# Layer 1 attention: the causal mask moved from matmuls on TensorE to selects on GpSimd

## The chip, the cores and the metric

The kernel runs on one core of a Trainium2 chip. The metric is the device time of one launch in microseconds, from the median of several runs. Beside it stands one profiled execution, from which all rows below come; its span is the time from its first to its last instruction.

The engines are PE (TensorE, with PEld for its weight loads), DVE (VectorE), ACT (ScalarE), POOL (GpSimd) and SP, which only issues DMAs here. Each has its own queue and works it off in order; they wait for each other through semaphores.

## The reference

The program is a four-layer transformer on an input of 8 sequences of 512 tokens with 128 features, each layer an attention and a feed-forward part. The change touches the attention of layer 1 alone:

```python
q, k, v = jnp.split(x @ w_qkv, [128, 160], axis=-1)      # 16 query heads, 4 key and value heads, 8 wide
q, k = _rope(_l2_qk_norm(q)), _rope(_l2_qk_norm(k))
k, v = jnp.repeat(k, 4, axis=2), jnp.repeat(v, 4, axis=2)
scores = jnp.einsum('bhqd,bhkd->bhqk', q, k) * scale
scores = jnp.where(causal, scores, -1e30)
out = jnp.einsum('bhqk,bhkd->bhqd', softmax(scores), v)
x = x + out.reshape(B, T, 128) @ w_o
```

So a key behind its query's position must get weight zero. The scores are small (normalised q and k), and the kernel takes the exponentials without subtracting a maximum.

## The kernel before, in words

`rope_attention` (L782) is one block of five engine programs that run over 11 steps, `s` from -3 to 8. Step s does the scores and values of sequence s, and the preparation of the sequences s+1, s+2 and s+3. A step has 20 places, `at` = 5 g + u: four groups g of four heads, five units u each.

- **One unit.** PE makes the scores of two halves of the array (L880), keys on partitions and queries along the row, into one of two PSUM buffers. Then four small matmuls (L890) add a large negative number to every score above the diagonal of the 128x128 blocks on the diagonal. ACT takes the exponential of the whole unit, 128x1024, into `pT` (L975). PE may write the scores of a unit when the exponential of the unit two before is done.
- **Values.** At units 1 to 4 of a group PE multiplies the exponentials of the group *before* with v (L912), for the key blocks j = 0, 1, 3, 2. Each waits for the exponential of its unit (1, 3, 3 and 4 of that group).
- **Other work on PE.** A table `ORDER` puts it at fixed places: "t" at 1 (transposes of the split q and k of sequence s+1, L935 and L937), "o" at 3, 8, 13 and 18 (transposes of the heads' results, L942), "p" at 5 (projections of s+2, L924), "a" at 10, "n" at 11 (transposes of the normalised x of s+3, L930), "y" at 15. All share the PSUM buffer `ps_w`: each waits until DVE has taken what the one before left there (`work_taken`).
- **DVE** follows the same places: it takes "t" into `q_turned` and `k_turned` (L1081), divides after each "o" (L1094, L1096), copies a group's values at u = 0 (L1089), takes "p" (L992). Between these it normalises and rotates q and k of s+2: squares at 6, sums at 7, three refinements at 8, 9 and 10, normalise at 12, rotate at 14 and 16. The last one (`rotated`, L1072 and L1073) writes `rot`.
- **POOL** does two things in a step: `normal_x` (s+3, L1158 to L1165), when DVE's statistics of place 4 are there, and `split` (s+2, L1178 to L1187), when `rotated` is there. The split cuts each fp32 number of q and k into three bf16 parts, in four pieces with a drain between them: cast, subtract, cast, subtract.
- **SP** loads the weights and tables at the start, and copies `q_turned` and `k_turned` into the stacked operands of the next sequence's scores, 24 DMAs for each sequence.

So a sequence goes from "p" through DVE's rotation, POOL's split and PE's "t" of the next step to the DMAs, and its scores start a step after that. Lines in the text are those of the kernel before.

Of the kernel before, what the change touches and what calls it, by code (L numbers as in the profile page):

```python
# [10 lines left out]
BF16 = mybir.dt.bfloat16  # L11
# [767 lines left out]
UNIT_QUERIES = ((3,), (3,), (2, 0), (2, 0), (1,))  # L779


def rope_attention(core, name, wqkv_in, wo_in, tables_in, masks_in, identb_in):  # L782

    nc = core.nc
    G, KV, PARTS = HEADS // 4, 4, 3
# [2 lines left out]
    PAIRS = HEADS // 2  # L788
    SCALE = float(1.0 / np.sqrt(np.float32(HD)))
    S = {n: core.sem(f"{name}_{n}") for n in (  # L790
        "loaded", "const_ready", "x_var", "xn_ready", "rotated", "split", "scores", "exp_done", "pv_done", "o_copied",
        "work_ready", "work_taken")}
    stacked = [core.sem(f"{name}_stacked{i}") for i in range(2)]

# [10 lines left out]
    with ExitStack() as ctx:  # L805
        sb = lambda n, s, dt=F32: core.sb(name + "_" + n, s, dt, ctx)
        wqkv, wo = sb("wqkv", [P, QKV]), sb("wo", [P, D])
        masks, identb = sb("masks", [P, 6, P], BF16), sb("identb", [P, P], BF16)
        QN, KN = TPB * QW, TPB * KW
        table, tmp = sb("table", [P, 2, (QN + KN) // 2]), sb("tmp", [P, 2, (QN + KN) // 2])  # L810
        qk, rot, rest = (sb(n, [P, QN + KN]) for n in ("qk", "rot", "rest"))
# [41 lines left out]
        @block.sync  # L853
        def _(sp):
            for dst, src in ((wqkv[:, :], wqkv_in), (table[:, :, :], tables_in), (identb[:, :], identb_in),
                             (masks[:, :, :], masks_in), (wo[:, :], wo_in)):
                sp.dma_start(dst, src).then_inc(S["loaded"], 16)
            for b in range(BATCH):
                sp.wait_ge(S["work_taken"], WORK["t", b, 0] + 1)
                if b >= 2:  # L860
                    sp.wait_ge(S["scores"], unit(b - 1, 0, 0))
                if b:
                    stack_queries(sp, b)
                stack_keys(sp, b)

        LOADED = 16 * 5
        STACKED = 16 * 24

        @block.tensor
        def _(pe):  # L870
            pe.wait_ge(S["loaded"], LOADED)

            def scores(b, g, u, par):
                i, pairs = b % 2, (2 * g, 2 * g + 1) if u == 4 else (2 * g + u % 2,)
                n = unit(b, g, u)
                items = [(p, j) for p in pairs for j in UNIT_KEYS[u]]
                for p, j in items:
                    _, at = key_at(p % 2, j)
                    w = BLK - j * P
                    pe.matmul(ps_s[:, n % 2, par, at:at + w], kT6[rows(par, 48), i, p // 4, j * P:(j + 1) * P],  # L880
                              qT6[rows(par, 48), i, p, j * P:BLK], start=(p, j) == items[0], stop=False,
                              skip_group_check=True)
                    yield
                blocks = ps_s[:, n % 2, par, :].rearrange("p (k c) -> p k c", c=P)
                blocks = blocks[:, 0:1, :] if u < 2 else blocks[:, 0::3, :] if u < 4 else blocks[:, 0::2, :]
                for half in range(2):
                    cut = slice(0, P) if half else slice(0, 64)
                    src = masks[rows(par, 64), 4 + half, cut]
                    src = src.rearrange("p (o c) -> p o c", o=1).to_broadcast([64, 1 if u < 2 else 2, cut.stop])
                    last = pe.matmul(blocks[:, :, cut], masks[rows(par, 64), half, :], src, start=False, stop=True,  # L890
                                     skip_group_check=True)
                    if half and par:
                        last.then_inc(S["scores"], 1)
                    yield

# [9 lines left out]
            def values(b, g, j):  # L905
                if j == 0:
                    if b * G + g >= 2:
                        pe.wait_ge(S["o_copied"], b * G + g - 1)
                pe.wait_ge(S["exp_done"], unit(b, g, {0: 1, 1: 3, 3: 3, 2: 4}[j]) + 1)
                for i in range(4):  # L910
                    u, at = key_at(i // 2, j)
                    last = pe.matmul(ps_o[32 * i:32 * i + 32, g % 2, j * P:BLK],  # L912
                                     vaug[:, b % 3, j, 2 * (i % 2) + g // 2, :],
                                     pT[:, g % 2, u, i % 2, at:at + BLK - j * P], start=(j == 0), stop=(j == 2))
                if j == 2:
                    last.then_inc(S["pv_done"], 1)
# [231 lines left out]
        @block.gpsimd  # L1148
        def _(pool):
            pool.memset(vaug[:, :, :, :, :], 0.0)  # L1150
            pool.drain()
            pool.memset(vaug[:, :, :, :, HD:HD + 1], 1.0)
            pool.drain()
            pool.sem_inc(S["const_ready"], 1)

            def normal_x(b):
                pool.wait_ge(S["x_var"], b + 1)
                pool.tensor_tensor(rstd[:, :], rstd[:, :], core.neghalf[:, 0:TPB], ALU.pow)  # L1158
                pool.drain()
# [9 lines left out]
            def split(b):  # L1169
                pool.wait_ge(S["rotated"], b + 1)  # L1170
                if b >= 1:
                    pool.wait_ge(S["work_ready"], WORK["t", b - 1, 0] + 1)
                by_tile = lambda a: (a[:, 0:QN].rearrange("p (t c) -> p t c", t=TPB),
                                     a[:, QN:QN + KN].rearrange("p (t c) -> p t c", t=TPB))
                srcs, left = by_tile(rot), by_tile(rest)
                part = lambda n: (q_part[:, n, :, :], k_part[:, :, n, :])
                for out, a in zip(part(0), srcs):
                    pool.tensor_copy(out, a)  # L1178
                pool.drain()
                for out, a, p in zip(left, srcs, part(0)):  # L1180
                    pool.tensor_tensor(out, a, p, ALU.subtract)
                pool.drain()
                for out, a in zip(part(1), left):
                    pool.tensor_copy(out, a)
                pool.drain()
                for out, a, p in zip(part(2), left, part(1)):
                    last = pool.tensor_tensor(out, a, p, ALU.subtract)  # L1187
                last.then_inc(S["split"], 1)

            for s in steps:  # L1190
                if live(s + 3):
                    normal_x(s + 3)
                if live(s + 2):
                    split(s + 2)


def layer1_attention(core, A):
    rope_attention(core, "l1a", A["L1_wqkv"], A["L1_wo"], A["c_rope"], A["c_half_masks"], A["c_masks"][2])


def alibi_attention(core, name, table_rows, wqkv_in, wo_in, q_rows_in, k_rows_in, masks_in, identb_in):
# [2237 lines left out]
```

## Time and profile before

| | |
|---|---|
| Median of 3 runs | 3763.57 us (3739.32, 3763.57, 3767.16) |
| The profiled execution, own time | 3742.77 us |
| its span | 3741.0 us |
| Layer 1 attention within the span | 1035 to 1324 us |
| Busy over the span: PE, DVE, ACT, POOL | 61%, 54%, 28%, 27% |

A row of a timeline gives start, duration, engine, line, operation, output <- input and how many were merged; in brackets how long the engine had been idle before it and what ended that. The clock column is the share of full speed that the TensorE clock was granted: 1.00 is 2.4 GHz and 0.50 is 1.2 GHz. The stage is one eleventh of the program: a step of 29 us within it is 0.8% of the whole.

### The profile page before, as it was taken

The page shows a single profiled execution, that of the slowest core. Times are in us where ns is not written, and L with a number is a line of the kernel's source. Part 1 is how long each engine was busy: PE and PEld are TensorE (multiplying, and loading weights), DVE is VectorE, ACT ScalarE, POOL GpSimd, SP SyncE. Part 2 cuts the span into 40 slices and gives each one's busy share as a digit, 9 for nine tenths or more (in the row PEclk, how much of TensorE's full clock was granted, in tenths as well). Part 3 has the DMA queues.
Part 4 walks back from the last instruction along what each step waited for, and adds up shares of the span by engine and source line. Part 5 has one row for each costly group of instructions (what it writes and reads, how often), then busy time and mean ns, then how long its engine had stood idle before and what let it go on. Part 6 is the DMA issues. An engine that isn't in the chain of part 4 may idle for free. (4 is left out here: it accounts for less than half of the span.)

```text
span 3741.0 us, 45268 instructions
## 1 busy us (share of the span) xinstructions
PE 2266.1 (61%) x14116; PEld 1358.3 (36%) x14124; DVE 2008.0 (54%) x4791; ACT 1046.3 (28%) x1648; POOL 999.4 (27%) x1296
## 2 busy tenths in 40 slices
PE   3564000872549947884299279631393888769997
PEld 2443000221324424673155179411271444423333
DVE  4665886445356451333255634253033667579997
ACT  3332000330126721331132045310120556612221
POOL 2000681010032116224400400012405442135555
PEclk8666555975769968997588555555695899889998
DMA  2001000000212201553100010000124232011110
GB/s 93 7 9 30 3 0 0 7 1 2 49 30 37 30 7 60 154 163 87 50 9 9 28 45 0 1 2 16 53 86 65 48 47 42 2 55 54 53 53 23
DMA packets 163001, 141.38 MB, mean 38 GB/s; under 512 B 83703, under 2 KB 144808, under 8 KB 161032
## 3 DMA queue, kind: packets, MB, share of 16 engines
q1 hardware_dynamic: 138152, 95.71, 10.9%
q0 software_dynamic: 14528, 41.26, 3.8%
q10 hardware_dynamic: 10176, 2.62, 0.5%
q8 instruction: 74, 1.21, 0.1%
q14 instruction: 71, 0.58, 0.1%
HBM read 88.53 MB, written 31.79 MB: 32 GB/s over the span
## 5 line engine op out<-in xcount | busy, mean ns | idle before, releaser
L2137 PE MATMUL l0o_ps_d<-l0a_qT_all,l0o_land 128*128 (+1 forms) x56 | 22.8, 407 | 303.8 <-DMA l0o_temp<-L_temp 303.8
L667 POOL TENSOR_TENSOR l3f_act<-l3f_half,l3f_gate 128x512 f32<-128x512 f32 x128 | 162.5, 1269 | 159.5 <-DVE l3f_half L640 99.3
L1444 ACT ACTIVATE l3a_pT<-l3a_ps_s 128x1024 f32<-128x1024 f32 x160 | 163.2, 1025 | 117.7 <-PE l3a_ps_s L1330 117.2
L975 ACT ACTIVATE l1a_pT<-l1a_ps_s 128x1024 f32<-128x1024 f32 x160 | 161.6, 1024 | 68.6 <-PE l1a_ps_s L890 67.6
L1316 PE MATMUL l3a_ps_m<-l3a_kT,l3a_qT 57*128 57x384 bf16 (+3 forms) x512 | 130.1, 324 | 63.0 <-DMA l3a_qT<-l3a_mT 23.7
L575 PE MATMUL l3f_ps_y<-l3f_act,l3f_w 128*128 128x512 f32 x256 | 144.1, 645 | 33.8 <-POOL l3f_act L667 33.8
L601 ACT ACTIVATE l3f_gate<-l3f_g 128x512 f32<-128x512 f32 x128 | 80.7, 630 | 280.9 <-DVE l3f_up L636 271.3
L640 DVE SCALAR_TENSOR_TENSOR l3f_half<-l3f_up,l3f_g 128x512 f32<-128x512 f32 x128 | 151.6, 1184 | 11.8
L3214 DVE SCALAR_TENSOR_TENSOR l1f_act<-l1f_ps_u,l1f_w,l1f_gate 128x256 f32<-128x256 f32 x132 | 60.1, 481 | 171.2 <-ACT l1f_gate L3183 171.1
L585 PE MATMUL l3f_ps_g<-xT,l3f_w 128*128 128x512 f32 x256 | 135.7, 612 | 12.0 <-DMA l3f_b<-L_b 9.9
L586 PE MATMUL l3f_ps_u<-xT,l3f_w 128*128 128x512 f32 x256 | 133.4, 603 | 0.0
L2137 PEld LDWEIGHTS l0o_ps_d<-l0a_qT_all,l0o_land 128*128 128x128 bf16 x64 | 6.1, 97 | 343.3 <-DMA l0o_temp<-L_temp 303.6
L1343 PE MATMUL l3a_ps_s<-l3a_qT,l3a_kT 60*128 60x128 bf16 (+3 forms) x512 | 120.7, 311 | 0.4 <-DMA l3a_qT<-l3a_mT 0.3
L1531 DVE TENSOR_REDUCE l3a_negm<-l3a_ps_m 128x1 f32<-128x512 f32 x128 | 82.3, 684 | 71.6 <-PE l3a_ps_m L1330 71.0
L2029 POOL TENSOR_SCALAR l0v_scaled<-l0v_m,l0v_rinv 128x13 f32<-128x13 f32 x60 | 19.4, 323 | 365.4 <-DVEq L2010 360.0
L3218 DVE TENSOR_TENSOR l2f_act<-l2f_ps_u,l2f_gate 128x384 f32<-128x384 f32 (+1 forms) x64 | 31.4, 491 | 152.9 <-ACT l2f_gate L3183 152.9
L3134 PE MATMUL l1f_ps_g<-l1f_xsT,l1f_w 128*128 128x256 f32 x264 | 85.2, 405 | 44.2 <-DVE l1f_act L3214 40.8
L2549 PE MATMUL l2r_ps_a<-l2r_kq,l2r_sdiag 128*128 128x64 f32 x256 | 58.4, 423 | 88.3 <-ACTq L2586 88.3
L634 DVE TENSOR_SCALAR l3f_g<-l3f_ps_g,l3f_b 128x512 f32<-128x512 f32 x128 | 94.9, 741 | 14.2 <-PE l3f_ps_u L586 13.4
L1330 PE MATMUL l3a_ps_m<-l3a_masks 64*128 64x128 bf16 (+2 forms) x640 | 100.1, 242 | 0.0
L2310 PE MATMUL l2p_ps<-xT,l2p_w_taps 128*128 (+2 forms) x192 | 90.1, 615 | 13.3 <-DVE l2p_w_taps L2385 13.3
L1388 PE MATMUL l3a_ps_o<-l3a_pT,l3a_vaug 128*32 128x512 f32 (+3 forms) x1024 | 97.3, 454 | 0.7 <-issue 0.5
(694 smaller groups left out, 6315.2 us busy)
## 6 DMA issues: line engine op xcount, KB each, us to landing
l3f_wb<-l3f_rows_dram SPq DMA_DIRECT2D x8, 2048.0 KB
l2f_w<-L_w SPq DMA_DIRECT2D x8, 768.0 KB
l3a_kT<-l3a_part SPq DMA_DIRECT2D x96, 64.0 KB
table_x<-zeros SPq DMA_DIRECT2D x1, 5632.0 KB
l1f_xs<-table_x SPq DMA_DIRECT2D x44, 128.0 KB
table_y<-l1f_y SPq DMA_DIRECT2D x44, 128.0 KB, 1.8
l1a_qT<-l1a_q_turned SPq DMA_DIRECT2D x84, 64.0 KB
l3a_qT<-l3a_part SPq DMA_DIRECT2D x84, 64.0 KB
```

Source lines behind the costliest of these rows:

```text
L575: pe.matmul(ps_y[:, u % 2, :], w2[:, k, c, :], act_out[:, s % 2, :], start=(c == 0), stop=(c == C - 1)).then_inc(down_done, 1)
L585: pe.matmul(ps_g[:, s % 2, :], w1[:, k, c, :], xb, start=True, stop=True)
L586: pe.matmul(ps_u[:, s % 2, :], w1[:, k, C + c, :], xb, start=True, stop=True)\
L634: dve.tensor_scalar(g_sb[:, s % 2, :], ps_g[:, s % 2, :], b1[:, k, c:c + 1], 7.0, ALU.add, ALU.min)
L640: dve.scalar_tensor_tensor(out=half[:, s % 2, :], in0=up[:, s % 2, :], scalar=-6.0, in1=g_sb[:, s % 2, :], op0=ALU.max, op1=ALU.mult)\
L667: pool.tensor_tensor(act_out[:, s % 2, :], half[:, s % 2, :], gate[:, s % 2, :], ALU.mult)\
L975: act.activation(pT[:, g % 2, u, :, :], ps_s[:, n % 2, :, :], ACT.Exp, scale=SCALE)\
L1316: pe.matmul(ps_m[:, par, at:at + w], qT6[rows(par, k), i, p, t * P:(t + 1) * P], kT6[rows(par, k), i, p, 0:w], start=(at, p) == items[0][0 ...
L1330: last = pe.matmul(blocks[:, :, cut], masks[rows(par, 64), half, :], src, start=False, stop=True, skip_group_check=True)
L1343: pe.matmul(ps_s[:, n % 2, par, at:at + w], kT6[rows(par, 60), i, p, j * P:(j + 1) * P], qT6[rows(par, 60), i, p, j * P:BLK], start=(p, j) ...
L1388: last = pe.matmul(ps_o[32 * i:32 * i + 32, j * P:BLK], vaug[:, b % 2, j, h, :], pT[:, g % 2, u, i % 2, at:at + BLK - j * P], start=(j == ...
L1444: act.activation(pT[:, g % 2, u, :, :], ps_s[:, n % 2, :, :], ACT.Exp, scale=SCALE)\
```

## The change

The four mask matmuls of each unit go, with the table they read and its load. POOL zeroes the upper triangles in `pT` after the exponential instead: a new function `mask(b, g, u)` waits for the exponential of the unit and runs one `affine_select` on 2x128 elements of each partition for each diagonal block (one block in units 0 and 1, two in units 2, 3 and 4: 32 selects in a step). The values now wait for a new semaphore, `masked`, where they waited for `exp_done`. POOL's program follows the places of a step: after the mask of each unit comes, at 6, `normal_x`, and at 16, 17, 18 and 19 one of the four pieces of the split.

```diff
-                             (masks[:, :, :], masks_in), (wo[:, :], wo_in)):
+                             (wo[:, :], wo_in)):
...
                 for p, j in items:
-                    pe.matmul(ps_s[:, n % 2, par, at:at + w], kT6[rows(par, 48), i, p // 4, j * P:(j + 1) * P],
-                              qT6[rows(par, 48), i, p, j * P:BLK], start=(p, j) == items[0], stop=False,
-                              skip_group_check=True)
-                    yield
-                blocks = ps_s[:, n % 2, par, :].rearrange("p (k c) -> p k c", c=P)
...
-                    last = pe.matmul(blocks[:, :, cut], masks[rows(par, 64), half, :], src, start=False, stop=True,
-                                     skip_group_check=True)
-                    if half and par:
+                    last = pe.matmul(ps_s[:, n % 2, par, at:at + w], kT6[rows(par, 48), i, p // 4, j * P:(j + 1) * P],
+                                     qT6[rows(par, 48), i, p, j * P:BLK], start=True, stop=True)
+                    if par and (p, j) == items[-1]:
                         last.then_inc(S["scores"], 1)
...
-                pe.wait_ge(S["exp_done"], unit(b, g, {0: 1, 1: 3, 3: 3, 2: 4}[j]) + 1)
+                pe.wait_ge(S["masked"], unit(b, g, {0: 1, 1: 3, 3: 3, 2: 4}[j]) + 1)
...
+            def mask(b, g, u):
+                pool.wait_ge(S["exp_done"], unit(b, g, u) + 1)
+                for at in ((0,), (0,), (0, 384), (0, 384), (0, 256))[u]:
+                    block = pT[:, g % 2, u, :, at:at + P]
+                    last = pool.affine_select(out=block, in_=block, compare_op=ALU.is_ge, fill=0.0, base=0,
+                                              pattern=[[0, 2], [1, P]], channel_multiplier=-1)
+                last.then_inc(S["masked"], 1)
...
             for s in steps:
-                if live(s + 3):
-                    normal_x(s + 3)
-                if live(s + 2):
-                    split(s + 2)
+                for g in range(G):
+                    for u in range(5):
+                        if live(s):
+                            mask(s, g, u)
+                        at = 5 * g + u
+                        if at == 6 and live(s + 3):
+                            normal_x(s + 3)
+                        if at >= 16 and live(s + 2):
+                            split(s + 2, at - 16)
```

On POOL, from the end of `normal_x` to the end of the split, in a step that does everything, before:

```order
L1165 TENSOR_SCALAR l1a_xn<-x,l1a_rstd,l1a_shift 128x128 x4
L1178 CAST l1a_q_part<-l1a_rot 128x512
L1178 CAST l1a_k_part<-l1a_rot 128x4x32
L1181 TENSOR_TENSOR l1a_rest<-l1a_rot,l1a_q_part 128x512
L1181 TENSOR_TENSOR l1a_rest<-l1a_rot,l1a_k_part 128x128
L1184 CAST l1a_q_part<-l1a_rest 128x512
L1184 CAST l1a_k_part<-l1a_rest 128x4x32
L1187 TENSOR_TENSOR l1a_q_part<-l1a_rest,l1a_q_part 128x512
L1187 TENSOR_TENSOR l1a_k_part<-l1a_rest,l1a_k_part 128x4x32
```

and with the change, where the lines of the split are 1179, 1183, 1187 and 1191:

```order
L1164 AFFINE_SELECT l1a_pT<-l1a_pT 128x2x128 x16
L1179 CAST l1a_q_part<-l1a_rot 128x512
L1179 CAST l1a_k_part<-l1a_rot 128x4x32
L1164 AFFINE_SELECT l1a_pT<-l1a_pT 128x2x128 x2
L1183 TENSOR_TENSOR l1a_rest<-l1a_rot,l1a_q_part 128x512
L1183 TENSOR_TENSOR l1a_rest<-l1a_rot,l1a_k_part 128x128
L1164 AFFINE_SELECT l1a_pT<-l1a_pT 128x2x128 x2
L1187 CAST l1a_q_part<-l1a_rest 128x512
L1187 CAST l1a_k_part<-l1a_rest 128x4x32
L1164 AFFINE_SELECT l1a_pT<-l1a_pT 128x2x128 x2
L1191 TENSOR_TENSOR l1a_q_part<-l1a_rest,l1a_q_part 128x512
L1191 TENSOR_TENSOR l1a_k_part<-l1a_rest,l1a_k_part 128x4x32
```

Sixteen selects now stand between `normal_x` and the split, and two between each pair of its pieces; ten more stand ahead of `normal_x`.

On PE, from the end of "t" at place 1 to "o" at place 3, before:

```order
L937 MATMUL l1a_ps_w<-l1a_identb,l1a_k_part 96x128
L880 MATMUL l1a_ps_s<-l1a_qT,l1a_kT 128x384 x2
L880 MATMUL l1a_ps_s<-l1a_qT,l1a_kT 128x128 x2
L890 MATMUL l1a_ps_s<-l1a_masks 128x2x64 x2
L890 MATMUL l1a_ps_s<-l1a_masks 128x2x128 x2
L912 MATMUL l1a_ps_o<-l1a_pT,l1a_vaug 32x384 x4
L880 MATMUL l1a_ps_s<-l1a_qT,l1a_kT 128x384 x2
L880 MATMUL l1a_ps_s<-l1a_qT,l1a_kT 128x128 x2
L890 MATMUL l1a_ps_s<-l1a_masks 128x2x64 x2
L890 MATMUL l1a_ps_s<-l1a_masks 128x2x128 x2
L912 MATMUL l1a_ps_o<-l1a_pT,l1a_vaug 32x128 x4
L942 MATMUL l1a_ps_w<-ident,l1a_oT 128x128 x4
```

and with the change:

```order
L927 MATMUL l1a_ps_w<-l1a_identb,l1a_k_part 96x128
L880 MATMUL l1a_ps_s<-l1a_qT,l1a_kT 128x384 x2
L880 MATMUL l1a_ps_s<-l1a_qT,l1a_kT 128x128 x2
L902 MATMUL l1a_ps_o<-l1a_pT,l1a_vaug 32x384 x4
L880 MATMUL l1a_ps_s<-l1a_qT,l1a_kT 128x384 x2
L880 MATMUL l1a_ps_s<-l1a_qT,l1a_kT 128x128 x2
L902 MATMUL l1a_ps_o<-l1a_pT,l1a_vaug 32x128 x4
L932 MATMUL l1a_ps_w<-ident,l1a_oT 128x128 x4
```

Two units lie between "t" and "o", and each has lost its four mask matmuls; nothing else moved.

## Rows read from the trace of the kernel before

**Rows 1.** Table by stretch: length, busy (instructions) PE, PEld, DVE, ACT, POOL, clock, DMA

```profile
1170.00:1200.00 30.00, 28.29 (x340) 14.13 (x337) 21.08 (x67) 21.29 (x22) 8.38 (x14) 1.00 0.24 35
```

**Rows 2.** Waits, 1108 to 1267 us: engine, line, awaited: total us, times, longest

```profile
POOL l1a_q_part L1178 <- DVE l1a_rot L1073: 93.1, 6, 23.2
PE l1a_ps_w L935 <- POOL l1a_k_part L1187: 6.3, 6, 1.6
```

**Rows 3.** Timeline, from the split through "t" to the first division

```profile
1203.13 0.61 POOL L1178 CAST l1a_q_part<-l1a_rot 128x512 bf16<-128x512 f32 x1 [13.66 <-DVE l1a_rot L1073]
...
1207.92 0.43 POOL L1187 TENSOR_TENSOR l1a_k_part<-l1a_rest,l1a_k_part 128x128 bf16<-128x128 f32 x1
1208.46 0.18 PEld L935 LDWEIGHTS l1a_ps_w<-l1a_identb,l1a_q_part 128*128 128x128 bf16 x3 [1.75 <-issue]
...
1211.60 0.66 PE L942 MATMUL l1a_ps_w<-ident,l1a_oT 128*128 128x128 f32 x4
1212.29 0.26 DVE L1094 RECIPROCAL l1a_rden<-l1a_ps_w 128x16 f32<-128x16 f32 x1 [1.42 <-PE l1a_ps_w L942]
```

**Rows 4.** Timeline of DVE one step earlier, and its stretch's row (length, busy, clock)

```profile
1183.31 0.26 DVE L1094 RECIPROCAL l1a_rden<-l1a_ps_w 128x16 f32<-128x16 f32 x1 [1.43 <-PE l1a_ps_w L942]
1186.27 0.89 DVE L992 COPY l1a_qk<-l1a_ps_w 128x512 f32<-128x512 f32 x2 [0.20 <-PE l1a_ps_w L924]
...
1183.31:1203.07 19.76, 17.53 (x58) 1.00 0.36 51
```

**Rows 5.** Timeline of PE's weight loads in one unit

```profile
1187.75 0.15 PEld L890 LDWEIGHTS l1a_ps_s<-l1a_masks 64*128 64x128 bf16 x4
1188.06 0.16 PEld L912 LDWEIGHTS l1a_ps_o<-l1a_pT,l1a_vaug 128*32 128x32 f32 x8 [0.16 <-issue]
```

**Rows 6.** Lines L2839 and L1178: count, min/median/max ns, first and last start, forms

```profile
L2839 POOL TENSOR_SCALAR_AFFINE_SELECT l1f_place_before<-l1f_place_ones x1: 294/294/294, 1373.0 to 1373.0; 128x128 f32<-128x128 f32 x1
L1178 POOL CAST l1a_q_part<-l1a_rot x8: 611/611/612, 1065.2 to 1260.7; 128x512 bf16<-128x512 f32 x8
L1178 POOL CAST l1a_k_part<-l1a_rot x8: 296/297/298, 1065.8 to 1261.3; 128x128 bf16<-128x128 f32 x8
```

**Rows 7.** Timeline: POOL's normal_x of one step, PE's "n" and "o" of place 18

```profile
1185.56 1.01 POOL L1158 TENSOR_TENSOR l1a_rstd<-l1a_rstd,neghalf 128x4 f32<-128x4 f32 x1 [6.20 <-DVE l1a_shift L1010]
1187.09 2.38 POOL L1165 TENSOR_SCALAR l1a_xn<-x,l1a_rstd,l1a_shift 128x128 f32<-128x128 f32 x4 [0.17 <-issue]
1194.51 0.66 PE L930 MATMUL l1a_ps_w<-ident,l1a_xn 128*128 128x128 f32 x4 [0.70 <-DVE l1a_aT L1102]
1203.88 0.66 PE L942 MATMUL l1a_ps_w<-ident,l1a_oT 128*128 128x128 f32 x4
```

**Rows 8.** PE: a wait in layer 3, clock by stretch (length, busy, clock), a transpose

```profile
3020.46 0.60 PE L1316 MATMUL l3a_ps_m<-l3a_kT,l3a_qT 57*128 57x512 bf16 x1 [4.61 <-DMA l3a_qT<-l3a_mT]
3016.00:3020.00 4.00, 0.00 (x0) 0.87 0.57 87
3020.00:3024.00 4.00, 3.54 (x22) 0.50 0.57 96
3024.00:3028.00 4.00, 4.00 (x44) 0.77 0.37 66
...
1119.94:1121.54 1.60, 0.00 (x1) 1.00 0.00 0
1044.84 1.09 PE L930 MATMUL l1a_ps_w<-ident,l1a_xn 128*128 128x128 f32 x4 [11.49 <-POOL l1a_xn L1165]
```

**Rows 9.** Timeline of ACT at place 4 of step 6 and at the last unit

```profile
1270.35 4.11 ACT L975 ACTIVATE l1a_pT<-l1a_ps_s 128x1024 f32<-128x1024 f32 x4 [0.41 <-PE l1a_ps_s L890]
1313.40 1.02 ACT L975 ACTIVATE l1a_pT<-l1a_ps_s 128x1024 f32<-128x1024 f32 x1 [0.41 <-PE l1a_ps_s L890]
```

**Rows 10.** Timeline: one refinement step of DVE beside POOL, and with POOL idle

```profile
1055.69 0.39 DVE L1037 TENSOR_TENSOR l1a_step<-l1a_root 128x80 f32<-128x80 f32 x1
1191.20 0.23 DVE L1037 TENSOR_TENSOR l1a_step<-l1a_root 128x80 f32<-128x80 f32 x1
```

More of the change, by code:

```diff
@@ L779, with rope_attention @@
 UNIT_QUERIES = ((3,), (3,), (2, 0), (2, 0), (1,))
-def rope_attention(core, name, wqkv_in, wo_in, tables_in, masks_in, identb_in):
+def rope_attention(core, name, wqkv_in, wo_in, tables_in, identb_in):
     nc = core.nc
@@ L790, in rope_attention @@
     S = {n: core.sem(f"{name}_{n}") for n in (
-        "loaded", "const_ready", "x_var", "xn_ready", "rotated", "split", "scores", "exp_done", "pv_done", "o_copied",
+        "loaded", "const_ready", "x_var", "xn_ready", "rotated", "split", "scores", "exp_done", "masked", "pv_done", "o_copied",
         "work_ready", "work_taken")}
@@ L807, in rope_attention @@
         wqkv, wo = sb("wqkv", [P, QKV]), sb("wo", [P, D])
-        masks, identb = sb("masks", [P, 6, P], BF16), sb("identb", [P, P], BF16)
+        identb = sb("identb", [P, P], BF16)
         QN, KN = TPB * QW, TPB * KW
@@ L864, in _ @@
                 stack_keys(sp, b)
-        LOADED = 16 * 5
+        LOADED = 16 * 4
         STACKED = 16 * 24
@@ L879, in scores @@
                     w = BLK - j * P
-                    pe.matmul(ps_s[:, n % 2, par, at:at + w], kT6[rows(par, 48), i, p // 4, j * P:(j + 1) * P],
-                              qT6[rows(par, 48), i, p, j * P:BLK], start=(p, j) == items[0], stop=False,
-                              skip_group_check=True)
-                    yield
-                blocks = ps_s[:, n % 2, par, :].rearrange("p (k c) -> p k c", c=P)
[L885 to L889, printed above, removed]
-                    last = pe.matmul(blocks[:, :, cut], masks[rows(par, 64), half, :], src, start=False, stop=True,
-                                     skip_group_check=True)
-                    if half and par:
+                    last = pe.matmul(ps_s[:, n % 2, par, at:at + w], kT6[rows(par, 48), i, p // 4, j * P:(j + 1) * P],
+                                     qT6[rows(par, 48), i, p, j * P:BLK], start=True, stop=True)
+                    if par and (p, j) == items[-1]:
                         last.then_inc(S["scores"], 1)
@@ L1167, in normal_x @@
                 last.then_inc(S["xn_ready"], 1)
[L1169 to L1188, printed above, removed]
@@ new lines, in _, with split @@
+            by_tile = lambda a: (a[:, 0:QN].rearrange("p (t c) -> p t c", t=TPB),
+                                 a[:, QN:QN + KN].rearrange("p (t c) -> p t c", t=TPB))
+            srcs, left = by_tile(rot), by_tile(rest)
+            part = lambda n: (q_part[:, n, :, :], k_part[:, :, n, :])
+            def split(b, n):
+                if n == 0:
+                    pool.wait_ge(S["rotated"], b + 1)
+                    if b >= 1:
+                        pool.wait_ge(S["work_ready"], WORK["t", b - 1, 0] + 1)
+                    for out, a in zip(part(0), srcs):
+                        pool.tensor_copy(out, a)
+                    pool.drain()
+                if n == 1:
+                    for out, a, p in zip(left, srcs, part(0)):
+                        pool.tensor_tensor(out, a, p, ALU.subtract)
+                    pool.drain()
+                if n == 2:
+                    for out, a in zip(part(1), left):
+                        pool.tensor_copy(out, a)
+                    pool.drain()
+                if n == 3:
+                    for out, a, p in zip(part(2), left, part(1)):
+                        last = pool.tensor_tensor(out, a, p, ALU.subtract)
+                    last.then_inc(S["split"], 1)
@@ L1197, in layer1_attention @@
+            for s in steps:
+                for g in range(G):
[7 more added lines that the diff above has]
+                            split(s + 2, at - 16)
 def layer1_attention(core, A):
-    rope_attention(core, "l1a", A["L1_wqkv"], A["L1_wo"], A["c_rope"], A["c_half_masks"], A["c_masks"][2])
+    rope_attention(core, "l1a", A["L1_wqkv"], A["L1_wo"], A["c_rope"], A["c_masks"][2])
```

## The prediction

> **What bounds the stage now.** I read the table by stretch first. In 30 us of layer 1's attention PE is busy 28.3, ACT 21.3, DVE 21.1 and POOL 8.4, at full clock [rows 1]. That looks like a stage bound by PE, where taking matmuls away pays. The waits say otherwise. In six steps POOL waits 93 us for DVE's rotation, but behind that PE's "t" waits each time for the last piece of POOL's split [rows 2]. So I followed one round in the timelines, from "t" to "t":
>
> - The split runs from 1203.13 to 1208.35 (1207.92 + 0.43), 5.22 us without a break, right behind the rotation, which ends at 1203.07; "t" starts at 1208.46, after PE stood 1.75 us [rows 3].
> - From the start of "t" to DVE's first division are 3.83 us (1208.46 to 1212.29): "t" itself, two units, and "o" of place 3, for which DVE waits [rows 3].
> - From that division to the end of the rotation DVE needs 19.76 us, with 17.5 us busy in 58 instructions. The rest is the 0.20 us wait for "p" and the small gaps of its drains; no other wait for PE is flagged [rows 4].
>
> 3.83 + 19.76 + 0.06 + 5.22 + 0.11 = 28.98 us, which is the step. So the loop is closed by DVE and POOL. PE stands in it with 3.83 us only, and all it does elsewhere, most mask matmuls too, runs beside DVE. Steps 6 and 7 have nothing to rotate, and there PE and ACT alone set the pace.
>
> **The change part by part.**
>
> *Mask matmuls removed.* In one unit the weights of the first mask matmul load at 1187.75 and those of the values at 1188.06: 0.31 us of PE for a unit [rows 5]. On the loop lie the two units between "t" and "o": 0.62 us. "p" comes earlier too, so DVE's 0.20 us wait goes: together -0.82 us a step. The other 18 units of a step give 5.6 us of PE time that nobody waits for. The load of the mask table goes at the entry; I take nothing for it.
>
> *Price of a select.* The trace has selects on 128x128 f32 only: 294 ns. A cast on POOL takes 297 ns for 128 elements and 611 for 512, so 0.82 ns for each further one [rows 6]; a select on 256 would be 0.29 + 128 x 0.82 ns = 0.40 us. The bounds are 0.29 (size costs nothing) and 0.59 (two selects of 128). I take 0.40, the slope of the nearest operation. Two in a row, with the 0.05 us by which neighbours overlap and the hand-over of a wait, come to 0.82 us.
>
> *Throughput of POOL.* 32 selects, 12.5 us, and the split's 5.2 and `normal_x`'s 3.9 (1185.56 to 1189.47 [rows 7]) are 21.6 us in a step of some 31: POOL does not become the bound by its load, and at 0.59 us (28 us) just not.
>
> *Waits of the values.* `masked` stands in for `exp_done`, four or five units before the values need it at places 1, 3 and 4, and four at place 2, with about 2 us left after the exponential. Queued on POOL in front of a select can be `normal_x`: it now starts after the mask of place 6 instead of at 1185.56, and keeps the selects of places 7 and 8 back by 3.9 us. They are covered: the values that need them come at place 12, behind "n", which waits for DVE until 1194.51 [rows 7]. `normal_x` itself ends about 3 us before that, so "n" is not later either. If this cover were gone it would cost 1 to 2 us a step.
>
> *The split in four pieces.* This stands on the loop. Between the first piece, which starts with the rotation's end, and the last stand the masks of places 17, 18 and 19, two selects each. PE and ACT run ahead of DVE here: "o" of place 18 waits only for DVE's division buffer, and that is free 0.9 us before the rotation's end. So these three exponentials are mostly done when POOL reaches them, and POOL goes through without a break: 5.22 + 3 x 0.82 = 7.7 us instead of 5.2. That is +2.46 us for each step whose split somebody waits for: those of steps 0 to 5, awaited in steps 1 to 6.
>
> *PE's stall and its clock.* PE's part from "o" of place 18 to "t" took 1203.88 to about 1207.6 [rows 7]; 0.6 us shorter and starting some 1.6 us earlier, it ends 2 to 3 us behind the rotation, and the split 7.7. So PE stands still for about 4.8 us before each "t", where it stood 1.75 before. The trace has the same in layer 3: after a wait of 4.61 us the clock, 1.00 before, was down at 0.50 in the first 4 us of work (1.2 GHz), and came back within the next 4; a stand of 1.6 us left it at 1.00 [rows 8]. Four transposes as in "o" take 1.09 us at the low level and 0.66 at the high one [rows 8, 3], a ratio of 1.65. The work from "t" to the division, 3.83 - 0.62 = 3.21 us, is just what falls into the slow time: 5.30 us, +2.09 in each of steps 1 to 6.
>
> *DVE and POOL at one port.* A refinement of 128x80 on DVE took 0.39 us beside POOL's `normal_x` and 0.23 without it [rows 10]. DVE spends about 7 of the 19.76 us on operations with two SBUF operands, and some 24 selects fall into that time, so about nine meet one; half of these hitting DVE at 0.1 us each gives 0.4 us a step. Bounds: nothing, and 1.7 us (each meeting costs DVE half a select). The Trainium skill, SBUF — State Buffer, section "Who interferes with whom", says that a VectorE instruction with two SBUF inputs and a GpSimd instruction that reads SBUF exclude each other for the whole instruction, whichever came first. The two refinement rows agree that DVE can be the loser; by the rule taken at its worst the step would get the 1.7 us.
>
> **Sum.** The round from "t" of step 0 to that of step 1 has the shorter PE part and the longer split, no slow clock: -0.82 + 2.46 + 0.4 = +2.04. The five rounds up to "t" of step 6 have it all: -0.82 + 2.09 + 2.46 + 0.4 = +4.13, so +20.7. Steps 6 and 7: from place 4 of step 6 to the last unit 35 units take 43.05 us (1270.35 to 1313.40), while four exponentials in a row take 4.11 [rows 9]; without masks ACT is the pacer, 35 x 1.03 = 36.0, and 0.5 us for what "y" and "a" still hold up: -6.6, against the slow "t" of step 6, +2.09 - 0.62 = +1.5. The values after the last exponential wait for one more mask, which PE's other values cover. In all 2.04 + 20.7 - 5.1 = **+17.6 us**. Against the profiled execution, 3742.77 us with 1.8 us around its span, that is 3760 us. The four times of this kernel lie in two pairs, 3739 and 3743, 3764 and 3767; into which pair a median of three falls is open, so I put the sum on the middle of the runs, 3753: **3771 us**.
>
> **Rivals.**
>
> - *PE sets the pace after all* (faster). If DVE's 19.76 us were stretched by PE in waits that the view does not flag, each step would lose up to 20 x 0.31 = 6.2 us, six rounds 37 and the last steps 7: 3709 us. For it speaks PE's 28.3 of 30 us; against it the unflagged stretch of DVE, and that "n" on PE waits for DVE (0.70 us [rows 7]). It would decide once more than about 4.1 us of the stretch were such waits. 0.07.
> - *The clock holds.* The stall stays short enough, or falls otherwise, and the 2.09 us of six steps go: +17.6 - 12.5 = +5, 3758 us. For it speaks that 1.6 us did nothing; against it the wait of 4.61 us, shorter than the 4.8 expected here. 0.2.
> - *The open prices at their upper ends* (slower). Selects of 0.59 us: six in the split +1.15; the port +1.3; the low clock lasting through "p", which then ends some 1.4 us after DVE is ready for it: +3.85 in six rounds, +23, 3794 us. Each end alone is possible, all together not likely. 0.18.
> - My forecast: 0.55, on its own 3748 to 3786, from the two pairs of runs and the bounds of the select.
>
> **How the numbers follow.** The clock's case and mine fill the range from the lower pair (3741 + 5, less 4 for selects of 0.29) up to the upper pair with my sum (3765 + 18) and most of the dear case: 3742 to 3795, leaving out the fast case and the end of the dear one, under 2 in 10. One per cent, 38 us, is about what a measurement of this kernel can tell from no change. Faster by that (below 3726) needs the first rival: 0.05. Slower (above 3801) needs the dear ends on top of the upper pair: 0.05. Within 1%: 0.90.
>
> **What would show it.** In the changed kernel a step from "t" to "t" should take about 33 us where it took 28.98, and steps 6 and 7 about 21 each. POOL's split should take 7.7 us from the first cast to the last subtraction; a select 0.40 us. PE should stand 4 to 5 us before "t", waiting for POOL's last `k_part`, and the granted clock should show 0.5 after it; 1.00 throughout would speak for the second rival. DVE should still be without flagged waits from the first division to the rotation, in 19.5 to 20.5 us. If ACT runs back to back through the middle steps, or DVE waits for PE in them, the loop was read wrong. I am wrong too if the values wait for `masked` for more than tenths of a microsecond.

## The result, and the profile after

The changed kernel is slower by 0.67%: the means of 20 runs of each kernel are 3780.25 us after and 3755.21 us before, a ratio of 1.0067 with a 95% interval of 1.0051 to 1.0083, so 19 to 31 us. The medians are 3783.42 us (3762.35 to 3791.34) and 3762.63 us (3736.56 to 3767.38); they differ by 20.8 us only, since the runs of the kernel before lie in two groups, 3737 to 3751 us and 3762 to 3767 us.

The two profiled executions differ by more: spans of 3782.6 and 3741.0 us. Layer 1's attention accounts for 25.9 us of that. It ends (first statistics of the feed-forward part) at 1350.46 us where it ended at 1324.50, with the first "t" at 1070.62 and 1070.54. What is left arose in layer 2, from 1845.47 to 2158.55 us before and from 1871.33 to 2203.17 after (18.8 us longer, of which some were given back later); the kernels are alike there, and in a second execution of the changed kernel the same stretch took 312.7 us, as before. Over the ten traces of this document it takes 312.7 to 319.0 us in seven and 331.9 to 337.9 us in three; why is open. So I compare stages, from the first "t" to the end of layer 1's attention: **253.96 us before, 279.84 after**. The difference, 25.9 us, is about that of the means, 25.0. (The attention's 289 us are a thirteenth of the span, not an eleventh.)

One round of the changed kernel, a timeline in the columns of [rows 3], from the split through "t" to the first division:

```profile
1150.94 0.61 POOL L1179 CAST l1a_q_part<-l1a_rot 128x512 bf16<-128x512 f32 x1 [1.86 <-DVE l1a_rot L1063]
...
1151.92 0.77 POOL L1164 TENSOR_SCALAR_AFFINE_SELECT l1a_pT<-l1a_pT 128x256 f32<-128x256 f32 x2
1152.66 1.17 POOL L1183 TENSOR_TENSOR l1a_rest<-l1a_rot,l1a_q_part 128x512 f32<-128x512 f32 x1
...
1157.87 0.43 POOL L1191 TENSOR_TENSOR l1a_k_part<-l1a_rest,l1a_k_part 128x128 bf16<-128x128 f32 x1
...
1158.44 0.48 PE L925 MATMUL l1a_ps_w<-l1a_identb,l1a_q_part 128*128 128x128 bf16 x3 [4.71 <-POOL l1a_k_part L1191]
...
1163.81 0.26 DVE L1084 RECIPROCAL l1a_rden<-l1a_ps_w 128x16 f32<-128x16 f32 x1 [2.18 <-PE l1a_ps_w L932]
```

The split takes 7.36 us (1150.94 to 1158.30), the select pairs standing in it without a gap. PE's matmuls stand idle for 4.71 us before "t" (I call this time PE's stand, and go by the matmuls for it below), and from "t" to the division it is 5.40 us instead of 3.83. The granted clock of that stretch, and DVE's stretch that follows, by the table by stretch (length, busy, clock); the first two rows are PE's of two rounds, the third is DVE's and answers [rows 4], the last has the columns of [rows 1]:

```profile
1158.41:1163.80 5.39, 5.36 (x46) 0.59 0.07 19
1226.02:1232.10 6.08, 6.05 (x46) 0.50 0.09 25
1163.81:1184.57 20.76, 18.74 (x58) 1.00 0.33 44
1160.00:1190.00 30.00, 25.07 (x235) 9.58 (x233) 21.27 (x63) 20.07 (x20) 18.20 (x41) 0.95 0.24 34
```

The waits between 1115 and 1300 us answer [rows 2], and the count of the selects (min/median/max ns) answers [rows 6]:

```profile
PE l1a_ps_w L925 <- POOL l1a_k_part L1191: 26.2, 6, 4.9
POOL l1a_q_part L1179 <- DVE l1a_rot L1063: 11.3, 6, 2.7
PEld l1a_ps_o L902 <- POOL l1a_pT L1164: 2.0, 5, 0.4
L1164 POOL TENSOR_SCALAR_AFFINE_SELECT l1a_pT<-l1a_pT x256: 401/406/953, 1093.2 to 1341.3; 128x256 f32<-128x256 f32 x128
```

PE waits for the split 26.2 us instead of 6.3, six times in both. For a select itself the values waited 2.0 us in all. A select that meets nobody takes 0.406 us.

Where the 25.9 us are, by the same reading of every round (durations in us; "t" to "t" is a round, six of them carry a longer split):

| part | before | after | sum of the differences |
|---|---|---|---|
| split, six rounds | 5.20 to 5.22 | 7.34 to 7.36 | +12.8 |
| "t" to the first division, six times | 3.83 | 5.18, 5.39, 5.61, 6.08, 6.09, 5.01 | +10.4 |
| the same in the round before these (a longer path there) | 18.90 | 19.71 | +0.8 |
| first division to the rotation's end, six times | 4.27, then 19.15 to 19.98 | 4.69, then 20.76 three times, 23.02, 19.68 | +7.0 |
| behind the last such division | 54.65 | 49.52 | -5.1 |

A steady round has gone from 28.98 us to between 33.5 and 33.9 us, one round to 36.64.

### The profile page after: what moved, and what is told of

It reads as the page before. It is cut to its first block and busy times, and to the rows that moved or that the text cites. A ratio compares the mean times of both kernels' runs of the same rounds, so it can differ in the third digit from the quotient of the medians.

```text
span 3782.6 us, 44243 instructions
## 1 busy us (share of the span) xinstructions
PE 2278.6 (60%) x13476; PEld 1350.0 (36%) x13484; DVE 2016.4 (53%) x4791; ACT 1044.1 (28%) x1648; POOL 1097.9 (29%) x1552
## 5 line engine op out<-in xcount | busy, mean ns | idle before, releaser
L667 POOL TENSOR_TENSOR l3f_act<-l3f_half,l3f_gate 128x512 f32<-128x512 f32 x128 | 162.2, 1267 | 159.7 <-DVE l3f_half L640 99.4
L1164 POOL TENSOR_SCALAR_AFFINE_SELECT l1a_pT<-l1a_pT 128x256 f32<-128x256 f32 x256 | 104.1, 430 | 89.3 <-ACT l1a_pT L965 86.6
L2319 PE MATMUL l2p_ps<-xT,l2p_w_taps 128*128 (+2 forms) x192 | 102.1, 683 | 14.5 <-DVE l2p_w_taps L2394 14.5
L902 PE MATMUL l1a_ps_o<-l1a_pT,l1a_vaug 128*32 128x512 f32 (+3 forms) x1024 | 101.2, 471 | 0.0
```

What stands on the lines that cost most here:

```text
L667: pool.tensor_tensor(act_out[:, s % 2, :], half[:, s % 2, :], gate[:, s % 2, :], ALU.mult)\
L1164: last = pool.affine_select(out=block, in_=block, compare_op=ALU.is_ge, fill=0.0, base=0, pattern=[[0, 2], [1, P]], channel_multiplier=-1)
L2319: last = pe.matmul(ps[:, s, j:SEQ], w_taps[:, s, j, :], core.xT[:, bass.ds(b * SEQ, SEQ - j)], start=(j == 0), stop=(j == 3))
```

## The experiments

All stages below go from the first "t" to the end of layer 1's attention. The lengths of the rounds repeat within hundredths from round to round, so they tell more than the ratios, whose intervals are about 0.25% wide on either side (9 us).

| kernel | steady round | "t" to division | division to rotation | split | last "t" to end | stage | ratio to before (95%) |
|---|---|---|---|---|---|---|---|
| before | 28.98 | 3.83 | 19.76 | 5.22 | 58.48 | 253.96 | |
| changed | 33.69 | 5.39 | 20.76 | 7.35 | 54.53 | 279.84 | 1.0067 (1.0051 to 1.0083) |
| split whole | 31.13 | 4.95 | 20.78 | 5.22 | 52.26 | 260.41 | 1.0005 (0.998 to 1.003) |
| no masks | 29.87, 28.39 | 4.99, 3.50 | 19.50 | 5.21 | 54.49 | 252.92 | 1.0001 (0.9977 to 1.0025) |
| PE kept at work | 31.71 | 3.48 | 20.76 | 7.35 | 53.12 | 267.38 | 1.0029 (1.0003 to 1.0055) |
| whole and at work | 29.67 | 3.59 | 20.75 | 5.21 | 52.30 | 253.44 | 1.0004 (0.9978 to 1.0029) |
| late split alone | 33.70, 32.58 | 6.40, 5.29 | 19.75 | 7.36 | 58.53 | 276.67 | 1.0067 (1.004 to 1.0093) |
| selects at 2 and 3 | 28.63 | 3.49 | 19.74 | 5.22 | 52.22 | 245.86 | 0.9994 (0.9962 to 1.0026) |
| selects at 2 to 4 | 28.50 | 3.49 | 19.60 | 5.22 | 53.23 | 246.40 | 0.9967 (0.9942 to 0.9992) |

**The split whole.** Does it matter that the selects stand between the pieces?

```diff
-                        if at >= 16 and live(s + 2):
-                            split(s + 2, at - 16)
+                        if at == 16 and live(s + 2):
+                            for n in range(4):
+                                split(s + 2, n)
```

> The changed kernel, but all four pieces of the split right behind the mask of place 16, the masks of places 17 to 19 after them. Theory (the six selects in the split cost POOL 2.13 us a round on the loop): the split takes 5.2 us again, PE's stand before "t" shrinks from 5.6 to about 3.4 us. Whether the clock falls after 3.4 us is open: if it holds, the round is 28.98 - 0.62 + 1.0 = 29.4 us and layer 1's attention ends about 3 us earlier than before the change; if it falls, 31.6 us and about 10 us later. Rival (the pieces are not to blame, the selects load POOL too much wherever they stand): the round stays above 33 us and the stage some 25 us longer than before the change.

Timeline of one round, and in a second fence PE's stretch from "t" to the division (length, busy, clock):

```profile
1179.32 0.61 POOL L1179 CAST l1a_q_part<-l1a_rot 128x512 bf16<-128x512 f32 x1 [1.85 <-DVE l1a_rot L1063]
...
1184.10 0.43 POOL L1191 TENSOR_TENSOR l1a_k_part<-l1a_rest,l1a_k_part 128x128 bf16<-128x128 f32 x1
1184.47 0.77 POOL L1164 TENSOR_SCALAR_AFFINE_SELECT l1a_pT<-l1a_pT 128x256 f32<-128x256 f32 x2
...
1184.67 0.33 PE L925 MATMUL l1a_ps_w<-l1a_identb,l1a_q_part 128*128 128x128 bf16 x3 [2.55 <-POOL l1a_k_part L1191]
```

```profile
1184.64:1189.59 4.95, 4.92 (x46) 0.66 0.10 28
```

The split is back at 5.21 us (1179.32 to 1184.53) and the round is 2.6 us shorter than in the changed kernel; the values waited at most 0.4 us for the selects kept back. The clock still fell, after a stand of 2.55 us, and came back sooner (a mean of 0.66 over the stretch, where the two rounds above had 0.59 and 0.50). The stage is 6.5 us longer than before the change, where I expected 10. The rival, by which the whole loss stays wherever the selects stand, is out; what stays is DVE's stretch of 20.78 us.

**No masks at all.** What is the PE part worth by itself? This kernel leaves out the masking, so it computes something else; its split is whole, as in the experiment above.

```diff
-                        if live(s):
-                            mask(s, g, u)
...
-                pe.wait_ge(S["masked"], unit(b, g, {0: 1, 1: 3, 3: 3, 2: 4}[j]) + 1)
+                pe.wait_ge(S["exp_done"], unit(b, g, {0: 1, 1: 3, 3: 3, 2: 4}[j]) + 1)
```

> Leaves out the masking altogether: no mask matmuls, no selects, values wait for the exponential; the split is whole. This measures what taking the mask matmuls from PE is worth by itself. Theory (loop of DVE and POOL, PE with two units on it): DVE from the first division to the rotation about 19.5 us, round 28.98 - 0.62 - 0.3 = 28.1 us if the clock holds and 30.2 if it falls after a stand of some 3.4 us; the tail from the last "t" 52 to 53 us where it was 58.5; the stage 12 us shorter than before the change, or level with it. Rival (PE sets the pace): round 23 us, the stage 40 us shorter.

PE's stretch from "t" to the division in three rounds and DVE's stretch of the middle one, and from the timeline PE's wait ahead of the last:

```profile
1150.80:1155.79 4.99, 4.96 (x46) 0.66 0.11 30
1180.67:1184.17 3.50, 3.47 (x46) 1.00 0.00 0
1209.06:1214.02 4.96, 4.93 (x46) 0.66 0.11 30
1184.17:1203.67 19.50, 17.48 (x58) 1.00 0.36 52
```

```profile
1209.09 0.33 PE L925 MATMUL l1a_ps_w<-l1a_identb,l1a_q_part 128*128 128x128 bf16 x3 [1.93 <-POOL l1a_k_part L1191]
```

With all 80 mask matmuls of a step gone and no price paid on GpSimd, the round falls from 28.98 to 28.39 us at best. PE does not set the pace; the rival with a round of 23 us is out. What PE gives is 0.33 us from "t" to the division and 0.26 in DVE's stretch. And even here the clock took it back: it fell at five of the six "t" from the third on, once after a stand of 2.75 us and four times after 1.92 or 1.93 us, and each round that began so was longer than before.

**PE kept at work.** Is the clock the reason that "t" to the division is longer?

```diff
                 if what == "t":
+                    if b >= 1:
+                        for n in range(64):
+                            pe.transpose(turned[:, n % 12 * P:(n % 12 + 1) * P], identb[:, :], identb[:, :])
                     pe.wait_ge(S["split"], b + 1)
```

> The changed kernel, with 64 transposes of the identity on PE ahead of every "t" but the first, written where "t" writes afterwards; they need about 3.5 us and fill PE's stand. Theory (the stand lowers the clock): the granted clock stays at 1.00 from the second round on, from "t" to the division 3.2 us where the changed kernel took 5.2 to 6.1, the round 31.5 us where it took 33.5 to 33.9 and no round of 36.6; the stage some 15 us shorter than in the changed kernel, 10 us longer than before the change. Rival (the work behind "t" is late because the values wait for the masks, not because of the clock): the round stays at 33.5 to 33.9 us.

The timeline of PE ahead of one "t", and the stretch behind it:

```profile
1185.48 3.75 PE L924 MATMUL l1a_ps_w<-l1a_identb 128*128 128x128 bf16 x64
...
1190.15 0.34 PE L928 MATMUL l1a_ps_w<-l1a_identb,l1a_q_part 128*128 128x128 bf16 x3 [0.93 <-POOL l1a_k_part L1194]
```

```profile
1190.15:1193.63 3.48, 3.48 (x46) 1.00 0.00 0
```

The 64 transposes shorten PE's stand to 0.93 us, the clock stays at full level (2.4 GHz) at every "t" from the third on, and 3.48 us instead of 5.4 follow, though the same masks are waited for as in the changed kernel. So work that computes nothing saves 2.0 us a round. The waits for masks are not it. The stage came out 267.4 us; 4.04 us of that are the transposes ahead of the second "t" (round 26.43 instead of 22.39), where nothing hides them.

**Both together.** The split whole, and 36 transposes from the third "t" on.

```diff
+                    if b >= 2:
+                        for n in range(36):
+                            pe.transpose(turned[:, n % 12 * P:(n % 12 + 1) * P], identb[:, :], identb[:, :])
```

> The changed kernel with the split whole right behind the mask of place 16 and, from the third "t" on, 36 transposes of the identity on PE ahead of "t". Theory (three separate losses: the selects in the split 2.13 us a round, the low clock 1.5 and more, DVE and GpSimd at one port 1.3): with two of them taken away the third alone stays. Clock at 1.00, from "t" to the division 3.5 us, DVE 20.75 us, split 5.22, the round 29.65 us; the last part 52.3 us; from the first "t" to the stage's end 251 to 252 us where the kernel before took 254.0 and the changed one 279.8. Rival (the stands of 2.5 us are not what lowered the clock in the whole split): the clock still falls, the round stays at 31.1.

PE's stretch from "t" to the division, and DVE's behind it:

```profile
1150.19:1153.79 3.60, 3.54 (x46) 1.00 0.03 5
1153.79:1174.53 20.74, 18.71 (x58) 1.00 0.28 48
```

The round is 29.67 us as expected: two losses are gone, and the third, DVE's stretch, stays at 20.74. The stage is 253.44 us (in the last round the transposes ended late and cost 1.5 us), so level with the kernel before: DVE's longer stretch eats what the last two steps gain.

**The late split alone.** The kernel before, mask matmuls and all, and only six selects on an unused tile between the pieces.

```diff
+            def hold():
+                for n in range(2):
+                    pool.affine_select(out=idle[:, n, :, :], in_=idle[:, n, :, :], compare_op=ALU.is_ge, fill=0.0,
+                                       base=0, pattern=[[0, 2], [1, P]], channel_multiplier=-1)
...
                 pool.drain()
+                if b >= 2:
+                    hold()
```

> The kernel before with all its mask matmuls, and only six selects on an unused tile between the pieces of GpSimd's split (from the third sequence on). Theory (the later end of the split costs its 2.13 us on the loop and, by the longer stand of PE, the clock too): split 7.35 us; PE's matmuls stand 0.87 + 2.13 = 3.0 us before "t", the clock falls for 3.4 us and "t" to the division takes 5.3 us instead of 3.83; the round 32.6 us, the stage 20 us longer; DVE unchanged at 19.76. Rival (with the mask matmuls kept, PE is busy enough and the clock holds): round 31.1 us, the stage 12 us longer. Second rival (the split is not on the loop): round 28.98.

PE's first matmul of one "t" with its wait, and PE's stretch from "t" to the division in two other rounds:

```profile
1189.28 0.48 PE L936 MATMUL l1a_ps_w<-l1a_identb,l1a_q_part 128*128 128x128 bf16 x3 [3.01 <-POOL l1a_k_part L1200]
```

```profile
1122.97:1128.26 5.29, 5.26 (x54) 0.68 0.12 32
1155.55:1161.95 6.40, 6.37 (x54) 0.54 0.12 29
```

The stage is 22.7 us longer, nearly the whole loss of the change, from 2.14 us a round of GpSimd time. Most of the rest of the price is the clock: a stand of 3.01 us (0.87 + 2.14; 3.7 and 3.4 in the first and the last) was enough in each of the six rounds, with the mask matmuls still on PE. DVE's stretch is as before the change (19.74 to 19.75 where it was 19.75 or 19.76), but for one round with 20.13 instead of 19.98. The rival, by which PE's mask matmuls keep the clock up, is out for a stand of this length; with shorter ones it was not tried. I had expected 5.3 us from "t" to the division throughout; in two rounds it was 6.4 and 6.6, the clock having fallen earlier and come back later.

**The changed kernel again**, for the round of 36.64 us.

> The changed kernel once more, for the lengths of its rounds: the theory expects 33.5 to 33.9 us in rounds where the low clock ends before "p", and 36 to 37 us in a round where it lasts through "p" and DVE waits for it. If the 36.6 us of one round of its first trace came from something else, it is not with a clock that stays low for more than 10 us.

The rounds were 33.48, 33.74, 33.91, 36.63 and 33.29 us (33.48, 33.69, 33.91, 36.64 and 33.28 the first time). In the long one of the first execution:

```profile
1234.09 2.93 PE L914 MATMUL l1a_ps_w<-l1a_wqkv,xT 128*128 128x192 f32 x8
...
1237.05 0.89 DVE L982 COPY l1a_qk<-l1a_ps_w 128x512 f32<-128x512 f32 x2 [1.94 <-PE l1a_ps_w L914]
```

DVE waited 1.94 us for "p". The same "p" in the round from 1158.41, and the clock (the column of 0.50) while "p" ran in the long one:

```profile
1164.92 1.57 PE L914 MATMUL l1a_ps_w<-l1a_wqkv,xT 128*128 128x192 f32 x8
...
1234.09:1237.02 2.93, 2.93 (x12) 2.49 (x10) 1.02 (x3) 1.02 (x1) 0.81 (x3) 0.50 0.57 67
```

So "p" took 2.93 us at the low clock, where it takes 1.57 at the high one; the clock was at 0.50 from before "t" until 11.9 us after its start. It is the same round both times; why the clock stays low for longer in just that one is open.

**Selects where no split waits.** The kernel before, with selects only at places 2 and 3 of each step and in steps 6 and 7.

```diff
+        by_pool = lambda n: n >= unit(BATCH - 2, 0, 0) or n % 20 in (2, 3)
...
+                if by_pool(n):
+                    return
...
             for s in steps:
+                for n in range(20):
+                    if live(s) and by_pool(unit(s, 0, 0) + n):
+                        mask(s, n // 5, n % 5)
```

> The kernel before, with the masks as selects on GpSimd only where no split waits behind them: at places 2 and 3 of every step (the two units between "t" and the division) and in all of steps 6 and 7; elsewhere the mask matmuls stay. Theory: split 5.22 and DVE 19.8 us as before, PE's stand under 2 us and the clock at 1.00, from "t" to the division 3.2 us, the round 28.36 us; the last part from the last "t" 53 us instead of 58.5; the stage 9 to 10 us shorter than before the change, a ratio of 0.9975. Rival (values that wait for a select cost what PE saves): round 28.9 us or more, ratio 1.000 or above.

The round is 28.63 us and the last part 52.22, 6.3 us shorter; the stage is 8.1 us shorter, where I expected 9 to 10. "t" to the division is 3.49 us, not 3.2. Where the other 0.3 us are, the timelines of PE show, first place 2 in this kernel and then in the kernel before:

```profile
1151.00 0.39 PE L883 MATMUL l1a_ps_s<-l1a_qT,l1a_kT 48*128 48x384 bf16 x4
1151.33 0.85 PE L923 MATMUL l1a_ps_o<-l1a_pT,l1a_vaug 128*32 128x384 f32 x8
```

```profile
1151.51 0.39 PE L880 MATMUL l1a_ps_s<-l1a_qT,l1a_kT 48*128 48x384 bf16 x4
1151.74 0.33 PE L890 MATMUL l1a_ps_s<-l1a_masks 64*128 64x128 bf16 x4
1152.00 0.85 PE L912 MATMUL l1a_ps_o<-l1a_pT,l1a_vaug 128*32 128x384 f32 x8
```

From the scores to the values it is 0.33 us without masks and 0.49 with them: a unit is 0.16 us shorter, not 0.31. The row of the mask matmuls begins 0.16 us before that of the scores ends.

**A step further**, place 4 as well (one number added to the rule above).

> The kernel before, with selects on GpSimd at places 2, 3 and 4 of every step and in all of steps 6 and 7, mask matmuls elsewhere. Theory: as with places 2 and 3 alone (round 28.64 us, last part 52.2), and "p" 0.16 us earlier, so that most of DVE's 0.20 us wait for it goes: round 28.5 us, from the first "t" to the stage's end 245 us, 9 us less than before the change, ratio 0.9976. Rival (selects of place 4 keep normal_x back or meet DVE's refinements): round 28.64 or more.

PE's wait ahead of one "t", and the stretches of PE and DVE behind it:

```profile
1149.09 0.33 PE L946 MATMUL l1a_ps_w<-l1a_identb,l1a_q_part 128*128 128x128 bf16 x3 [0.87 <-POOL l1a_k_part L1207]
```

```profile
1149.06:1152.55 3.49, 3.46 (x46) 1.00 0.00 0
1152.55:1172.16 19.61, 17.59 (x58) 1.00 0.37 52
```

The round is 28.50 us: "p" comes earlier and DVE's stretch is 0.14 us shorter. PE's stand is 0.87 us as before, the clock at full level, and the split 5.22 us. The ratio is 0.9967 (0.9942 to 0.9992), so this version is faster than the changed kernel and, by an interval that just leaves out 1, than the kernel before. By the trace its stage is 7.6 us shorter (0.20%), which lies in the interval; I expected 9. The last part is 1.0 us longer than with places 2 and 3, since its last projection "y" ran at the low clock (2.08 us instead of 1.16); the variant with places 2 and 3 has the same stage within 0.6 us, but its ratio, 0.9994, does not tell it from no change.

## Why the prediction held, step by step

The forecast was 3771 us, 17.6 us more than 3753, the middle of the four runs known then, with a range of 3742 to 3795 and no change within 1%; the median was 3783, and the stage grew by 25.9 us. Of the 12 us between 3771 and 3783 nearly ten lie in the base, as the median of the kernel before turned out at 3763. The range is 53 us wide and would have held, on the base measured, any sum from -21 to +32 us, so that it held says little; the steps say more. The mechanism was the one forecast. By its own steps:

- **The loop** of "t", DVE and the split: right. Without any masks the round shrank by 0.59 us only, and six selects in the split lengthened it by themselves.
- **The price of a select**, 0.40 us from the slope of the casts: 0.406 measured. Two in a row with their hand-over cost 0.71 us, not 0.82 (the split 2.14 us longer, forecast 2.46): 1.9 us too much in six rounds.
- **The waits of the values**: right, 2.0 us in all.
- **PE's stall and its clock**: the fall was right, and the low level cost from "t" to the division 2.07 us on the mean (5.56 less the 3.49 that the full clock takes), forecast 2.09; single rounds lie between 1.5 and 2.6, so that the mean fits this well is in part luck. The stand by which I judged it was mixed: the 1.75 us of [rows 3] are the weight loads' (5.58 after), the 4.61 of [rows 8] the matmuls' (4.70 after, 0.87 before). The rival that the clock holds was further off than I gave it: stands of 1.93 us (in most rounds) and of 2.55 to 3.01 us (in all) lowered it too.
- **Mask matmuls removed**: the step's size was wrong. I read the distance from the mask's weights to the values' weights in [rows 5], 0.31 us, as time that would go; the values would still have had to come behind the scores, and 0.16 us a unit went. So 0.34 us for the two units, not 0.62.
- **DVE and POOL at one port**: the term that was mis-sized most, 0.4 us a round against 1.26 measured (20.76 less the 19.50 without selects). The rotation in the changed kernel, DVE's timeline and the selects beside it, and then the same four multiplications without selects (the kernel without masks):

```profile
1179.62 0.41 DVE L1054 TENSOR_TENSOR l1a_rot<-l1a_qk,l1a_table 128x256 f32<-128x256 f32 x1
1179.66 1.72 POOL L1164 TENSOR_SCALAR_AFFINE_SELECT l1a_pT<-l1a_pT 128x256 f32<-128x256 f32 x3 [0.39 <-ACT l1a_pT L965]
1179.95 0.62 DVE L1055 TENSOR_TENSOR l1a_rot<-l1a_qk,l1a_table 128x256 f32<-128x256 f32 x1
1180.50 0.62 DVE L1056 TENSOR_TENSOR l1a_tmp<-l1a_qk,l1a_table 128x256 f32<-128x256 f32 x1
1181.04 0.62 DVE L1057 TENSOR_TENSOR l1a_tmp<-l1a_qk,l1a_table 128x256 f32<-128x256 f32 x1
```

```profile
1199.34 0.41 DVE L1054 TENSOR_TENSOR l1a_rot<-l1a_qk,l1a_table 128x256 f32<-128x256 f32 x1
1199.67 0.42 DVE L1055 TENSOR_TENSOR l1a_rot<-l1a_qk,l1a_table 128x256 f32<-128x256 f32 x1
1200.01 0.42 DVE L1056 TENSOR_TENSOR l1a_tmp<-l1a_qk,l1a_table 128x256 f32<-128x256 f32 x1
1200.34 0.42 DVE L1057 TENSOR_TENSOR l1a_tmp<-l1a_qk,l1a_table 128x256 f32<-128x256 f32 x1
```

  Such a meeting costs DVE 0.20 us and the select about as much (three take 1.72 us, where three alone take 1.1). I had guessed 0.1 us for half of nine meetings. Over one stretch (from 1197.74) the 58 instructions took 1.29 us longer than without masks: 0.20 each for three multiplications of the rotation and one of the normalising, 0.34 for two refinements together, 0.11 for one small operation. DVE's copies out of PSUM (0.69 us) and its sums over one operand were not longer beside selects. Nor was its longest operation with two operands, the square of 128x640; there the select alone lost (0.91 us), as the changed kernel shows, and then the kernel without masks:

```profile
1167.76 0.83 DVE L1009 TENSOR_TENSOR l1a_rot<-l1a_qk 128x640 f32<-128x640 f32 x1
1167.94 0.91 POOL L1164 TENSOR_SCALAR_AFFINE_SELECT l1a_pT<-l1a_pT 128x256 f32<-128x256 f32 x1 [1.35 <-ACT l1a_pT L965]
...
1188.06 0.83 DVE L1009 TENSOR_TENSOR l1a_rot<-l1a_qk 128x640 f32<-128x640 f32 x1
```

  The Trainium skill, SBUF — State Buffer, section "Who interferes with whom", has this as a rule for instructions with two SBUF inputs against GpSimd's reads; the trace agrees that these two delay each other. It does not show them excluding each other for the whole instruction: multiplications that alternate with selects start 0.54 us apart (1180.50 to 1181.04), where a multiplication alone takes 0.34 from start to start (1199.67 to 1200.01) and a select alone 0.36, together 0.70. The upper bound of 1.7 us, worked out by every meeting costing half a select, was nearer than the value I took.
- **The low clock through "p"**, a part of the rival with dear ends: it came true in one round of six, with 2.0 us.
- **Steps 6 and 7**: the gain was smaller than forecast, 5.1 us behind the last division instead of 6.6. From place 4 of step 6 to the last unit, the two rows below, 35 units took 38.6 us where I reckoned 36.5 (43.05 before, [rows 9]):

```profile
1301.28 4.96 ACT L965 ACTIVATE l1a_pT<-l1a_ps_s 128x1024 f32<-128x1024 f32 x5 [0.24 <-PE l1a_ps_s L880]
...
1339.87 1.02 ACT L965 ACTIVATE l1a_pT<-l1a_ps_s 128x1024 f32<-128x1024 f32 x1 [0.24 <-PE l1a_ps_s L880]
```

  ACT runs up to five exponentials in a row there, but waits 0.23 to 0.33 us for PE's scores thirteen times, 3.4 us together, where I had left 0.5. With selects at 2 and 3 the same 35 units take 38.6 us too; of its 6.3 us from the last "t" on, 0.9 come from "y" at the full clock (1.16 us instead of 2.08).

Sum of the misses: -1.9 for the split, +1.6 for "t" to the division (the smaller saving), +1.4 in the round ahead of the steady ones, +5.8 in DVE's stretch (contention, and the one wait for "p"), +1.5 at the end: 8.4 us, from 17.6 to 25.9 within rounding.

## What to carry to other kernels

Before work is moved to an idle engine, find what that engine does on the loop: here GpSimd was busy 8 us in 30, but its 5 us of split closed the loop, and what was put between its pieces cost every round, while the same selects behind the split or in steps without one left the split as it was. Work taken from an engine that waits anyway gives almost nothing, and a longer stand of PE can cost as much again as the delay that made it (1.4 to 2.8 us for 2.14 in the late split), since what follows runs at the low clock. Where two engines read SBUF side by side, count the two-operand instructions that meet: here a multiplication of 128x256 beside selects lost a fifth of a microsecond, a refinement of 128x80 about a twentieth to a tenth, and the square of 128x640 nothing.

## What the runs showed of the hardware

- TensorE's granted clock fell to 0.50 (1.2 GHz) around stands of its matmuls that were much shorter than the 4.61 us of [rows 8]: 3.01 us (the late split), 2.55 us (the steady rounds with the whole split), and 1.93 us without masks, where it fell in four of the five rounds with this stand (two of the three shown) and held in the other. With 0.87 us and with 0.93 us it never fell, nor in the single rounds with 1.60 us (the kernel before) and 1.71 us (selects at 2 to 4). What decides at 1.93 us is open; nothing here tells it apart.
- Transposes of a constant put into the stand kept the clock at 1.00 and were worth 2.0 us a round, with results that are overwritten.
- Selects of 128x256 that met DVE's two-operand instructions took up to 0.95 us instead of 0.41, and DVE's multiplications of 128x256 0.62 instead of 0.42: both sides lose. Beside the square of 128x640 only the select lost.
